# Attention recommender: the order of three independent pieces inside a pipelined step

## The edit

Three reorderings; every instruction stays as it is. On TensorE, in the steps of layer 0 (k = 2 and 5), the scores (and in k = 5 the dnn product) stand ahead of the out product instead of behind it. On ScalarE, in every step, the exponentials stand ahead of the copy of the first head's keys and of the copies of the turned rows. On VectorE, in every step, the low part of the next step stands behind the normalizing (or the marks) instead of ahead of it.

```diff
 # TensorE, step
-                if lay != LASTL and there(i3, k3):
+                if k % L == 1 and there(i3, k3):
                     out_product(i3, k3)
                 if there(i1, k1):
                     scores(i1, k1)
...
                     dnn_product(i)
+                if k % L == 2 and there(i3, k3):
+                    out_product(i3, k3)
                 if there(i, k):
                     pe.wait_ge(low_done[lay], count(i, k))
                     keys_product(i, k, 0)
 # ScalarE, step
+                if there(i1, k1):
+                    exponentials(i1, k1)
                 if there(i, k):
                     copy_keys(i, k, 0)
                 for n, s in enumerate(turns(i, k)):
                     copy_rows(i, s, n)
-                if there(i1, k1):
-                    exponentials(i1, k1)
 # VectorE, step
                 if at(k3)[0] != LASTL and there(i3, k3):
                     add_out(i3, k3)
-                if there(i2, k2):
-                    low_part(i2, k2)
                 if there(i1, k1):
                     if at(k1)[0] == LASTL:
                         add_marks(i1, k1)
                     else:
                         norm(i1, k1)
+                if there(i2, k2):
+                    low_part(i2, k2)
```

## The program it belongs to

```python
e = emb_table[ids]                       # 2048 items x 24 fields x 128, float32
att = e
for l in range(3):                       # three attention layers, two heads of 64
    Q, K, V = att @ Wq[l], att @ Wk[l], att @ Wv[l]
    probs = softmax(einsum('bhfd,bhgd->bhfg', Q, K), axis=-1)
    att = einsum('bhfg,bhgd->bhfd', probs, V) + att
att_out = att.reshape(B, F * E) @ final_w
dnn_out = sigmoid(relu(relu(e.reshape(B, F * E) @ W1 + b1) @ W2 + b2) @ W3 + b3)
return sigmoid(att_out + dnn_out)
```

## The kernel as it stood

| | before |
|---|---|
| time, median of 3 runs | 1263.96 us (1260.72 to 1264.47) |
| profiled execution, time / span | 1262.25 us / 1260.3 us |
| TensorE (PE) busy, granted clock | 1198.9 us, 0.99 mean |
| TensorE weight loads (PEld) busy | 1083.5 us |
| VectorE (DVE) busy | 896.6 us |
| ScalarE (ACT) busy | 875.5 us |
| PE busy in the first 50 us, in the last 60 us | 28.79 us, 40.70 us |
| DMA, mean | 48 GB/s |

### Profiler output for the unedited kernel

How to read it: one execution, slowest core, us unless ns; L and a number is a source line. 1 busy time by engine, 2 the same in 40 slices (tenths; PEclk the granted TensorE clock), 3 DMA queues, 4 the chain that set the end, 5 groups by cost and what they waited for, 6 DMA issues and landing times.

```text
span 1260.3 us, 58004 instructions
## 1 busy us (share of the span) xinstructions
PE 1198.9 (95%) x24799; PEld 1083.5 (86%) x24799; DVE 896.6 (71%) x1565; ACT 875.5 (69%) x1459; POOL 377.1 (30%) x424
## 2 busy tenths in 40 slices
PE   5689999999999999999999999999999999999975
PEld 4688888998898898899888889889988988988974
DVE  3466777777777777777777777777777777777754
ACT  4567677677677777767767777777776777777743
POOL 6433232233233233223323323322332332331000
PEclk9899999999999999999999999999999999999988
DMA  3121121121112112112211211211211121121110
GB/s 79 48 59 47 46 58 42 48 56 50 46 50 57 41 48 58 42 50 54 52 44 50 56 40 50 58 42 48 56 48 48 50 56 42 48 58 37 28 24 10
DMA packets 42683, 60.61 MB, mean 48 GB/s; under 512 B 18432, under 2 KB 20120, under 8 KB 42652
## 3 DMA queue, kind: packets, MB, share of 16 engines
q1 hardware_dynamic: 30364, 34.96, 11.8%
q0 software_dynamic: 12288, 25.19, 7.0%
HBM read 26.53 MB, written 0.01 MB: 21 GB/s over the span
## 4 chain that ended last, share of the span: by engine, by line
PE 90%; DVE 3%; DMA 2%; SPq 2%; issue 2%; ACT 1%; ACTq 0%; DVEq 0%
PE keys_ps L425 33%; PE values_ps L445 18%; PE out_ps L367 15%; PE scores_ps L381 12%; PE values_ps L405 3%; PE out_ps L460 3%; PE out_ps L399 2%; DMA blocks<-probsT 2%; SPq L291 2%; PE values_ps L417 2%; DVE probsT L758 1%; DVE probs L751 0%; DVE row_sum L747 0%; DMA b_sb<-in_L_rec_b_dram 0%; DVE low L739 0%
## 5 line engine op out<-in xcount | busy, mean ns | idle before, releaser
L322 POOL DMA_INDIRECT rows<-in_L_rec_emb_table_dram,ids_now x384 | 366.7, 955 | 718.3 <-PE out_ps L460 617.9
L615 ACT COPY keys<-keys_ps 128x768 f32<-128x768 f32 x384 | 307.8, 801 | 237.7 <-PE keys_ps L425 236.1
L445 PE MATMUL values_ps<-wv_sb,input 128*128 128x128 f32 x2048 | 283.7, 282 | 0.0
L445 PEld LDWEIGHTS values_ps<-wv_sb,input 128*128 128x128 f32 x2048 | 257.4, 192 | 21.4 <-ACT values L591 21.4
L425 PE MATMUL keys_ps<-high,mT_high 128*128 128x384 f32 x768 | 234.5, 387 | 5.6 <-DVE low L739 5.6
L367 PE MATMUL out_ps<-blocks,values 128*64 128x96 f32 x4096 | 200.0, 250 | 34.5 <-DMA blocks<-probsT 33.2
L367 PEld LDWEIGHTS out_ps<-blocks,values 128*64 128x64 f32 x4096 | 178.4, 138 | 61.1 <-issue 54.1
L709 DVE TENSOR_REDUCE row_max<-scores_ps 128x16 f32<-128x384 f32 x192 | 107.1, 558 | 142.0 <-PE scores_ps L381 141.9
L425 PE MATMUL keys_ps<-high,mT_low 128*128 128x384 f32 x768 | 197.4, 339 | 0.0
L425 PE MATMUL keys_ps<-low,mT_high 128*128 128x384 f32 x768 | 197.3, 339 | 0.0
L739 DVE TENSOR_TENSOR low<-input,high 128x768 fp32r<-128x768 f32 x192 | 182.0, 948 | 3.4 <-ACT high L582 3.4
(11 more groups left out here) (88 smaller groups left out, 923.9 us busy)
## 6 DMA issues: line engine op xcount, KB each, us to landing
blocks<-probsT SPq DMA_DIRECT2D x512, 64.0 KB
rows<-in_L_rec_emb_table_dram,ids_now POOLq DMA_INDIRECT x384, 2.5
w_sb<-in_L_rec_W_dram SPq DMA_DIRECT2D x1, 384.0 KB
x_int<-in_r_x_dram SPq DMA_DIRECT2D x1, 192.0 KB, 2.4
wq_sb<-in_L_rec_Wq_dram SPq DMA_DIRECT2D x1, 192.0 KB
wk_sb<-in_L_rec_Wk_dram SPq DMA_DIRECT2D x1, 192.0 KB
wv_sb<-in_L_rec_Wv_dram SPq DMA_DIRECT2D x1, 192.0 KB
cst<-consts_dram SPq DMA_DIRECT2D x1, 145.5 KB, 3.0
```

The source lines that it names most:

```text
L322: nc.gpsimd.indirect_dma_start(out=rows[:, s * GPS + k, :], out_offset=None, in_=emb_table, in_offset=bass.IndirectOffsetOnAxis(ap=ids_now ...
L445: last = nc.tensor.matmul(values_ps[:, (jt % TV) * E:(jt % TV + 1) * E], inputs[lay][:, p, jt * QB:(jt + 1) * QB, :].rearrange("p b f -> p ...
L615: nc.scalar.copy(keys[:, h, :, :].rearrange("p b f -> p (b f)").rearrange("p (c n) -> p c n", c=2), keys_ps[:, h, :, 0:HALF]).then_inc(key ...
```

## Forecast, written ahead of the run

The prediction took TensorE to bound the kernel, busy 296.79 of 300 us in the steady stretch. Its sum was 1264 - 10 - 5 + 3, and 2 us more gained at the ends: 1250 us, likely between 1237 and 1263.

## Measured

Run time went up by 0.78%.

The change made the kernel slower: 1274.19 us (1270.99 to 1274.65, 5 runs) against 1263.96 us before (1260.72 to 1266.54, 5 runs), ratio 1.0078 with a 95% interval of 1.0062 to 1.0093. The profiled execution has a span of 1272.8 us, 12.5 us more than before, at the same granted clock (0.988 against 0.990).

What follows compares the result with a forecast made beforehand.

Steps and rivals of the forecast that it cites:

- the third term of the sum: Layer-1 steps, ScalarE: exponentials ahead of the keys' copy delay the copies behind them about 0.05 us, 64 times, 3 us.
- The waits for the block DMAs: Out product on TensorE: blocks leave about 2 us earlier, nearly all steady waits for them go, gaining 10 us.
- The waits for the values' copy in layer-0 steps: Values product's weight loads on TensorE: half of 21.4 us waiting goes, half of that real TensorE time, gaining 5 us.
- The two ends: Filling and emptying of the pipeline: a little more gain, 2 us.
- The low part, expected to end before its keys product: VectorE: the low part moves back by about 2 us but should still end before its keys product.
- The strongest way to the other side: Low part, or layer-0 scores awaiting second keys' copy, last on TensorE by 0.2 us in most of 190 steps: about 1285 us.

## Looking back

### Why the prediction was wrong

The prediction was 1250 us, faster, with a range of 1237 to 1263 us; measured were 1274.19 us against 1263.96 us before.

**Main cause.** In the layer-1 steps, putting the exponentials ahead of the first keys' copy makes both copies on ScalarE, and through them the second half of the values product on TensorE, wait for the row maximum and the subtraction on VectorE. From the second keys product to that values product passed 1.62 us instead of 1.14 us, 64 times, 30 us. Undoing this order in the layer-1 steps alone took the changed kernel from 1274.2 to 1245.2 us; making it alone in the kernel before took that from 1264.1 to 1273.1 us. It cost more in the changed kernel because the change also made the row maximum later there, 1.48 us after the start of the scores instead of 1.16 or 1.33 us.

**The step that failed** is the third term of the sum: "putting the exponentials between costs the copies behind them about 0.05 us, 64 times, 3 us". In the changed kernel it measured 30 us. Two errors lie in it.

First, it was read from a single step, with the subtraction done at 647.08 and the copy starting at 647.09. That step was not typical. The third gather came 0.98 us late there (the gap of GpSimd ahead of it was 1.28 us, usually 0.30 us), and so the row maximum was early, 1.05 us after the start of the scores; in the other steps at this place (k = 1) it came 1.31 to 1.35 us after it. In the typical step of before the subtraction ended about 0.15 us after the copy's start. That alone makes 0.16 us per step and some 10 us, as the order made alone in the kernel before showed.

Second, the term took the row maximum's time as fixed, and the change moved it. With the low part behind the normalizing, the low part runs at the same time as the second gather, which takes 1.31 us instead of 0.95 us; the third gather starts 0.78 us after the start of the scores instead of 0.25 or 0.45 us, and the row maximum comes at 1.48 us instead of 1.16 or 1.33 us. With the third gather held until after the row maximum, this came at 0.95 us and the changed kernel took 1241.2 us, though the order on ScalarE was as in the change. So in the changed kernel the loss needs both, the order and the late row maximum, and removing either one removes all of it. The kernel before had a late row maximum already (1.16 or 1.33 us, not 0.95 us), which is why the order cost 9 us there.

**The waits for the block DMAs**, put at 10 us: the mechanism and about the size held. The block DMAs leave 2.1 to 2.3 us earlier, 1.1 us before the start of the layer-1 step's scores instead of 1.0 or 1.2 us after it. Between 60 and 1200 us these waits of the out product fell from 15.2 to 2.5 us.

**A gain that the sum did not have.** In the kernel before, the scores of the layer-1 steps at k = 1 took TensorE 0.97 us up to its next product, in all but one of 24 steps, with the third gather starting in their middle. After the change they take 0.82 us: 0.15 us x 32 = 5 us. That the change moved the gather out of the scores was luck.

**The waits for the values' copy in layer-0 steps**, put at 5 us: the direction held, the size did not. The time from the second keys product to the second half of the values product fell there from 1.143 to 1.130 us, 0.9 us in all: the waits of the weight loads, which the 5 us were taken from, were hardly time of TensorE.

**The two ends**, put at 2 us: the filling gained nothing (0.6 us later at 200 us), and emptying the pipeline gained about 4 us. With the order on ScalarE put right in the layer-1 steps, the filling gained 2.2 us and the emptying 5.7 us. The low part, expected to end before its keys product, did so in the steady stretch (0.3 us of waits between 60 and 1200 us), but over the whole span TensorE's waits for it rose from 5.6 to 14.0 us, nearly all of it at the ends.

**The strongest way to the other side** named the low part, or the scores in layer-0 steps waiting for the second keys' copy, coming last on TensorE. The second did occur, in a small way: 13.2 us of waits of the weight loads, and 0.09 to 0.15 us more per layer-0 step, (0.09 + 0.15) x 32 = 8 us. It is contained in the 1245.2 us with the order on ScalarE put right in layer 1, so it wasn't what turned the result. The copies behind the exponentials, which did, were in the sum with a tenth of their size, and the prediction's ways to the slower side did not name them.

### What to carry to other kernels

On an engine that runs its list in order, ask of a piece that is moved forward not only whether its own work is wanted earlier, but when its input is ready in the typical step; if that lies after the input of the piece that it overtakes, everything behind it inherits the difference. Read a margin of a few hundredths of a microsecond from many steps, and look at what the other engines did in the one that is shown: a step in which one of them happened to be late is a different schedule. Choosing the order by step kind (the exponentials first in layers 0 and 2, behind the keys' copy in layer 1) turned a loss of 0.8% into a gain of 1.6%; leaving that order and holding one gather per half group until the row maximum is done turned it into 1.9%.

### What the runs showed of the hardware

In these kernels the start of a gather issued from GpSimd delayed engines that were not waiting for it. With the gather 0.42 or 0.44 us after the start of the scores and the block DMAs landing behind it, TensorE stopped in the middle of the scores and they took 1.65 us instead of 0.82 us (the low part put back ahead of the normalizing in layer-2 steps); with the gather near their end, at 0.78 us (the changed kernel), VectorE's row maximum, which reads only PSUM, came 0.5 us late although VectorE was idle; with it after the row maximum neither happened, and the first of these kernels went from 1331.4 to 1240.4 us.

Most of it needs both, the gather and block DMAs landing at about that time. With these DMAs held in the changed kernel, 0.15 us of the 0.53 us were left. With the gather held and the DMAs landing as before, nothing was left. And the kernel before had the gather at the same 0.45 us as the slowest kernel, but its block DMAs left only 1.2 us after the start of the scores; there the scores took 0.97 us and the row maximum came at 1.33 us:

```profile
682.66 1.04 PE L381 MATMUL scores_ps<-keys,input 128*32 128x48 f32 x64
...
683.11 0.95 POOL L322 DMA_INDIRECT rows<-in_L_rec_emb_table_dram,ids_now  x1 [0.30 <-issue]
...
683.64 0.62 PE L425 MATMUL keys_ps<-high,mT_high 128*128 128x384 f32 x2
...
683.99 0.56 DVE L709 TENSOR_REDUCE row_max<-scores_ps 128x16 f32<-128x384 f32 x1 [0.21 <-PE scores_ps L381]
```

The record of semaphore updates tells where the row maximum loses its time: at the signal by which TensorE reports the scores as finished. It came 1.45 us after their start in the changed kernel, 1.08 us with the block DMAs held and 0.93 us with the gather held, and each time the row maximum started 0.02 us behind it. TensorE's own next product started at 0.82 us and was reported finished 2.1 us after the start of the scores in all three, and the signals of ScalarE's copies in the same stretch came 0.01 us after their ends.

The gather's own stretching from 0.95 to 1.31 us under the low part, which reads two SBUF tensors, agrees with the Trainium skill, "SBUF — State Buffer", section "Who interferes with whom": a VectorE instruction with two SBUF inputs contends with a GpSimd instruction that reads SBUF, and the gather reads its row numbers there. The later the low part ends, the longer the gather: 1.31 us where the low part still had 0.49 us to run at the gather's start, 1.71 us where it had 0.89 us (the low part put back ahead of the normalizing in layer-2 steps, third gather held). The same section says that TensorE never waits on anyone and that a reduction on this chip does not contend with GpSimd. The row maximum agrees with that, since it started right behind its signal each time. TensorE's stop in the middle of the scores, from 0.82 to 1.65 us, vanished when only gathers were moved, so here the measurement decides: TensorE did lose time beside a gather, whether or not a port of SBUF has to do with it.

Why TensorE's signal comes late and why TensorE stops beside a gather and landing DMAs was not found; the profile calls the stop "issue" and names no releaser, and no run here settles it.
